# Layer 0's first four destination ranges by a matrix product on TensorE instead of scattered chunks, with the other groups unrolled

**Profile.** One profiled execution on the slowest core, in us unless ns is written; L12 is line 12 of the kernel. 1 busy time (PEld: TensorE's weight loads), 2 busy tenths in 40 slices (PEclk: granted clock), 3 DMA queues, 4 the chain that ended last, 5 costly groups with the idle time before them and its releaser, 6 DMA issues.

```text
span 4359.8 us, 58514 instructions
## 1 busy us (share of the span) xinstructions
PE 3172.9 (73%) x18391; PEld 2233.3 (51%) x18438; DVE 2210.5 (51%) x7818; ACT 1196.8 (27%) x2875; POOL 2798.2 (64%) x2530
## 2 busy tenths in 40 slices
PE   2877777767666666576996799777666767499976
PEld 2665555555454445464453455455555554355543
DVE  6877666667776776454223222532232237222239
ACT  1434444444444445453002200320000006100016
POOL 3778777778655555633774677037777754577765
PEclk9999898888888777777997799878888889699985
DMA  8676777777655566765784477254444424777743
GB/s 290 85 127 88 128 127 128 127 127 115 113 108 104 107 120 122 169 192 151 226 252 130 128 213 216 71 188 134 135 134 141 129 85 154 255 222 218 217 136 107
DMA packets 487676, 655.96 MB, mean 150 GB/s; under 512 B 80920, under 2 KB 430346, under 8 KB 482506
## 3 DMA queue, kind: packets, MB, share of 16 engines
q0 software_dynamic: 181152, 280.89, 34.1%
q1 hardware_dynamic: 306218, 371.32, 26.7%
HBM read 416.76 MB, written 235.25 MB: 150 GB/s over the span
## 4 chain that ended last, share of the span: by engine, by line
PE 31%; POOL 22%; DVE 16%; issue 15%; DMA 10%; ACT 3%; DVEq 2%; SPq 1%; POOLq 0%; ACTq 0%
POOL rows_buf L662 16%; PE PSA L693 12%; POOL A L1120 5%; DVE accT L1021 5%; DMA T<-S 3%; PE PSA L711 3%; PE PSA L467 3%; PE PSA L947 3%; DMA A<-rows_buf,big 3%; PE PSA L989 3%; PE PSA L927 3%; DVE big L975 1%; DVEq L1006 1%; PE PSA L997 1%; DVE stat L475 1%
## 5 line engine op out<-in xcount | busy, mean ns | idle before, releaser
L1120 POOL DMA_INDIRECT A<-rows_buf,big x782 | 1220.9, 1561 | 541.4 <-issue 370.5
L662 POOL DMA_INDIRECT rows_buf<-T,idx x840 | 796.0, 948 | 280.5 <-issue 262.3
L711 PE MATMUL PSA<-S,rows_buf 128*128 128x128 bf16 (+2 forms) x5736 | 586.7, 265 | 318.3 <-DMA rows_buf<-X,idx 204.7
L711 PEld LDWEIGHTS PSA<-S,rows_buf 128*128 128x128 bf16 (+2 forms) x5736 | 551.2, 154 | 384.5 <-issue 271.6
L762 DVE TENSOR_TENSOR accT<-PSA,accT 128x256 f32 (+2 forms) x342 | 129.1, 378 | 1188.2 <-PE PSA L711 1183.4
L662 POOL DMA_INDIRECT rows_buf<-X,idx x528 | 502.6, 952 | 313.5 <-issue 309.9
L1021 DVE TENSOR_TENSOR accT<-PSA,accT 128x784 f32 (+1 forms) x464 | 380.8, 821 | 229.4 <-PE PSA L989 152.3
L989 PE MATMUL PSA<-big 128*128 128x272 bf16 (+2 forms) x789 | 234.1, 366 | 358.2 <-DVE accT L1021 355.8
L947 PE MATMUL PSA<-XRS,rows_buf 128*128 128x256 f32 x1564 | 427.6, 423 | 7.1 <-DMA XRS<-in_xpad 5.6
L927 PE MATMUL PSA<-rows_buf,S 128*128 128x128 f32 x1564 | 286.8, 342 | 117.7 <-ACT S L913 117.7
L947 PEld LDWEIGHTS PSA<-XRS,rows_buf 128*128 128x128 f32 x1564 | 328.7, 222 | 52.5 <-issue 5.8
(11 more groups left out here) (224 smaller groups left out, 5658.9 us busy)
## 6 DMA issues: line engine op xcount, KB each, us to landing
XRS<-Ad SPq DMA_DIRECT2D x144, 512.0 KB
Ad<-accT SPq DMA_DIRECT2D x28, 1568.0 KB, 6.0
rows_buf<-Ad SPq DMA_DIRECT2D x72, 512.0 KB
XRS<-in_xpad SPq DMA_DIRECT2D x244, 128.0 KB, 2.7
A<-accT SPq DMA_DIRECT2D x4, 6272.0 KB
rows_buf<-A SPq DMA_DIRECT2D x48, 512.0 KB, 4.2
Awd<-accT SPq DMA_DIRECT2D x6, 3136.0 KB, 10.9
X<-rows_buf SPq DMA_DIRECT2D x144, 128.0 KB, 2.0
```

What stands on the lines that cost most here:

```text
L662: s_hg[i % RING].on(pool.indirect_dma_start(Gv(i % RING, j), None, table, bass.IndirectOffsetOnAxis(idx[:, c:c + 1], 0)), 16)
L711: last = pe.matmul(PS[i % 2][0:F, W * h:W * h + W], Gv(i % RING, j)[:, o:o + F], hits[:, i % SRING, j, :], start=j + part == 0, stop=j == ...
L1120: pool.indirect_dma_start(A, bass.IndirectOffsetOnAxis(tgt[:, c:c + 1], 0), G[:, g % RING, j, :], None, compute_op=ALU.add).then_inc(s_k[n ...
```

**Timings so far.**

| | before |
|---|---|
| median of 3 runs | 4368.79 us (4364.82 to 4371.36) |
| profiled execution, its own time | 4361.09 us |
| span of its trace | 4359.8 us |
| mean granted TensorE clock | 0.854 of full speed |
| PE busy | 3172.9 us (73%) |
| DVE busy | 2210.5 us (51%) |
| ACT busy | 1196.8 us (27%) |
| POOL busy | 2798.2 us (64%) |
| first and last scatter of layer 0 issued at | 89.5 and 1791.7 us |

**Task.**

```python
# layer 0, as it is called: reads rows at dst (sorted), adds them at src (random)
msgs = edge_weight[:, None] * x[dst]
agg = segment_sum(msgs, src, num_segments=6250)
x = layernorm(x + agg @ W.T)
# layers 1 to 3: sums at dst of rows read at src (layer 2 weighted by edge_weight)
```

**Patch.** The windows' bounds all become multiples of four, so that 28 windows now cover 524 chunks (before 544) in 444 units; the first 16 windows cover 404 (before 412), and the first 6 still 252. The first four windows are 208 chunks, 52 groups. Their chunks are no longer scattered: their blocks of `Awd`, already built, are loaded back in 49 tiles, turned by TensorE and multiplied with the windows' 128 rows of `x`, four products to a tile, and the result is stored as the fourth copy of `A`; three copies are left to the scatters. The remaining groups are unrolled as 143 steps, with the units of windows 0 to 5 and of later ones placed alternately; the one-hots of the next step's units stand between the evictions of this step's. The last group and whatever a window doesn't cover go through a loop of at least one pass that does one group at a time.

```diff
-        step = 4 if w % 4 == 0 or w == HWIN else 2 if c < 282 else 1
+        step = 4
+COPIES = 3
+XWIN = 4
+G0 = BND[XWIN] // CG
+NCOLD = NG - 1 - G0
+ORDER = [x for i in range(HWIN) for x in (i, HWIN + i)][:2 * HWIN - 1]
+ORDER += [w for w in range(NWIN) if w not in ORDER]
...
+def dense_step(t):
+    return DENSE0 + t * (NCOLD - 2 - DENSE0) // NT
...
+        def hot_degrees(i):
...
+            for j in range(CG):
+                last = pe.matmul(PS[3][:, 0:W], onesb[:, :], SuH[:, :, j], start=j == 0, stop=j == CG - 1)
...
+        def dense_load(t):
...
+            s_ld[t % 2].mark(("dense", t), sp.dma_start(Dn[t % 2][0:r, :, :],
+                                                        Awd[0:XWIN, 0:r, W * t:W * t + W].rearrange("w p s -> p w s")), 16)
...
+        def dense_turn(t, i):
...
+            for w in range(XWIN):
+                last = pe.transpose(PS[1][:, 128 * w:128 * w + r], Dn[t % 2][0:r, w, :], ident[0:r, 0:r])
...
+        def dense_product(t):
...
+            for w in range(XWIN):
+                last = pe.matmul(PS[3][0:r, 0:D], TT[t % 2][:, w, 0:r], xw[:, w, :], start=w == 0, stop=w == XWIN - 1)
...
+        def dense_store(t):
...
+            s_st[t % 2].mark(("dense", t), sp.dma_start(A[3 * AR + 128 * t:3 * AR + 128 * t + rows(t), :], HO[0:rows(t), t % 2, :]), 16)
...
+        def unit_out(u):
+            q = u.at - FIRST[u.w].at
+            if q % 8 == 0:
+                spread.offs = nc.values_load_multi_w_load_instructions(
...
-        with nc.Fori(0, R, engines=LOOP0):
...
-            for g in range(NG):
...
-                if g + 1 < NG:
-                    prepare(g + 1)
-                for u in us[0:1]:
+        for i in range(NCOLD):
+            us = units_of(i)
+            if i + 1 < NCOLD:
+                prepare(i + 1)
+            for u in us[0:1]:
+                unit_out(u)
+            degree_add(i)
+            if 1 <= i <= G0:
+                hot_degree_add(i - 1)
+            if i + 1 < G0:
+                hot_hits(i + 1)
+            following = units_of(i + 1)
+            for u in following[0:1]:
+                onehots(u)
+            for k in range(1, max(len(us), len(following))):
+                for u in us[k:k + 1]:
                     unit_out(u)
-                v.wait_ge(s_M, g + 1)
...
-                onehots(g + 1)
-                for u in us[1:]:
-                    unit_out(u)
+                for u in following[k:k + 1]:
+                    onehots(u)
...
+        with nc.Fori(0, M0, engines=LOOP0):
...
```

More of the change, by code:

```diff
@@ new lines, with __init__, natural_units @@
+class Unit:
+    def __init__(self, c, k, w, n):
+        self.c, self.k, self.w, self.n = c, k, w, n
+        self.hot = w < HWIN
+def natural_units():
+    us = []
+    for lo, hi, k, n in ((0, PAIR, 2, NS), (PAIR, HOTW, 1, NS), (HOTW, TWO, 2, US), (TWO, HOT, 1, US)):
+        for c in range(lo, hi, k):
+            us.append(Unit(c, k, next(w for w in range(NWIN) if c < BND[w + 1]), n))
+    for i, u in enumerate(us):
+        u.number = i
+    return us
+NATURAL = natural_units()
+UNITS = [u for w in ORDER for u in NATURAL if u.w == w]
@@ L69, in buffer_of, with unit_at @@
+NU = len(UNITS)
+NUW = sum(u.hot for u in UNITS)
+for i, u in enumerate(UNITS):
+    u.at = i
+    u.hots = sum(q.hot for q in UNITS[:i])
+    u.first = i == 0 or UNITS[i - 1].w != u.w
+    u.place = sum(q.k for q in UNITS[:i])
+FIRST = {w: next(u for u in UNITS if u.w == w) for w in range(NWIN)}
+FINAL = {w: [u for u in UNITS if u.w == w][-1] for w in range(NWIN)}
+TURN = {w: i for i, w in enumerate(ORDER)}
+def unit_at(p):
+    return next(u for u in UNITS if u.place + u.k > p)
 def buffer_of(w):
-    return w % 2 if w < HWIN else w % 4
+    return TURN[w] % 2 if TURN[w] < LASTHOT else (TURN[w] - LASTHOT) % 3
@@ L74, in user_before @@
 def user_before(w):
[L76 to L97, removed]
@@ L100, with cleared_at, place_units @@
-STEP = unit_steps()
-def units_of(g):
-    return [u for u in range(NU) if STEP[u] == g]
+    return max((p for p in range(NWIN) if TURN[p] < TURN[w] and buffer_of(p) == buffer_of(w)), key=TURN.get, default=None)
+def cleared_at(w, i):
+    return FINAL[w].step + 3 + i // 2
+def place_units(room):
+    cost = lambda u: 1.2 * u.k + 0.4
+    total, t, hot = sum(cost(u) for u in UNITS), 1.0, None
+    for w in ORDER:
+        before = user_before(w)
+        if before is not None:
+            t = max(t, cleared_at(before, 3) + 1)
+        if hot is not None and (w < HWIN or buffer_of(w) == 2):
+            t = max(t, cleared_at(hot, 2) + 1)
+        for u in UNITS:
+            if u.w == w:
+                u.step = int(t)
+                t += cost(u) * room / total
+        hot = w if w < HWIN else hot
+    return UNITS[-1].step
@@ L107, in rows, with units_of @@
+ROOM = NCOLD
+while place_units(ROOM) > NCOLD - 6:
+    ROOM -= 1
+DENSE0 = cleared_at(HWIN - 1, 3) + 1
+def dense_step(t):
+    return DENSE0 + t * (NCOLD - 2 - DENSE0) // NT
+def units_of(i):
+    return [u for u in UNITS if u.step == i]
 def rows(t):
@@ L116, in chunks, with taken @@
     return min(CG, NC - CG * g)
[L119 to L126, removed]
+def taken(k, i):
+    return sum(c % COPIES == k for c in range(CG * G0, CG * (G0 + i + 1)))
 class Count:
@@ L313, in build @@
     s_io.by(sp)
-    for k in range(CG):
+    for k in range(COPIES):
         s_zero[k].on(sp.dma_start(A[AR * k:AR * k + 6272, :].rearrange("(p r) d -> p (r d)", p=128), zeros[:, 0:49 * D]), 16)
@@ L320, in build @@
     red = Z.rearrange("p a b -> p (a b)")
-    mnB, mxB, mxN = (red[:, 256 * i:256 * i + NG] for i in range(3))
+    mnB = red[:, 0:NG]
     neg = red[:, 1024:1024 + NG * CG]
@@ L412, in build @@
         s_d.by(e)
-    R = nc.values_load(rnd[0:1, 0:1], engines=LOOP0, min_val=1, max_val=1 << 20,
-                       skip_runtime_bounds_check_because="worked out from the edges")
+    M0 = nc.values_load(ctl[0:1, 5:6], engines=LOOP0, min_val=1, max_val=1 << 24,
+                        skip_runtime_bounds_check_because="worked out from the edges")
     s_g = nc.alloc_semaphore("s_g")
@@ new lines, in dense_store, with window_out @@
+        def dense_store(t):
+            s_ca.of(sp, ("dense", t))
+            s_st[t % 2].mark(("dense", t), sp.dma_start(A[3 * AR + 128 * t:3 * AR + 128 * t + rows(t), :], HO[0:rows(t), t % 2, :]), 16)
+        def window_out(w):
+            if w < HWIN:
+                sp.wait_ge(s_aew, FINAL[w].hots + 1)
+                sp.dma_start(Awd[w, :, :], Aww).then_inc(s_aww, 16)
+            sp.wait_ge(s_ae, FINAL[w].at + 1)
+            if TURN[w] >= 2:
+                sp.wait_ge(s_aw[TURN[w] % 2], 16 * (TURN[w] // 2))
+            sp.dma_start(Ad[w, :, :], Aw[buffer_of(w)]).then_inc(s_aw[TURN[w] % 2], 16)
@@ new lines, in transfers, with source_rows @@
+        def transfers(p):
+            if p < NCOLD:
+                load_x(p)
+            for t in range(NT):
+                if dense_step(t) + 3 == p:
+                    dense_store(t)
+            for w in ORDER:
+                if FINAL[w].step + 1 == p:
+                    window_out(w)
+            if p == DENSE0 + 1:
+                load_dense_rows()
+            for t in range(NT):
+                if dense_step(t) + 1 == p:
+                    dense_load(t)
+        def source_rows(i):
+            if i >= 1:
+                pe.wait_ge(s_eq, i)
+            for j in range(CG):
+                c = CG * (G0 + i) + j
+                o = PS[0][:, 128 * j:128 * j + 128]
+                pe.matmul(o, srch[:, c:c + 1].broadcast_to([128, 128]), identb[:, :], start=True, stop=False)
+                last = pe.matmul(o, srcl[:, c:c + 1].broadcast_to([128, 128]), identb[:, :], start=False, stop=True)
+            last.then_inc(s_sr, 1)
@@ new lines, in prepare @@
+        def prepare(i):
+            g = G0 + i
+            if i >= 2:
+                v.wait_ge(s_M, i - 1)
+            v.tensor_tensor(Su[:, i % 2, :, :], iota4, cur16[:, g:g + 1, :].broadcast_to([128, W, CG]), ALU.is_equal).then_inc(s_su, 1)
+            v.wait_ge(s_sr, i + 1)
+            v.tensor_tensor(Eq[:, i % 2, :, :], PS[0].rearrange("p (j e) -> p j e", j=CG),
+                            srcf[:, g, :].unsqueeze(2).broadcast_to([128, CG, 128]), ALU.is_equal).then_inc(s_eq, 1)
+            v.wait_ge(s_eq, i + 1)
+            for j in range(CG):
+                last = v.tensor_tensor_reduce(out=junk[:, j, :], in0=Eq[:, i % 2, j, :], in1=lower[:, :], scale=1.0, scalar=0.0,
+                                              op0=ALU.mult, op1=ALU.add, accum_out=cnt[:, g, j:j + 1])
+            last.then_inc(s_cn, 1)
+            v.wait_ge(s_cn, 2 * i + 1)
+            v.scalar_tensor_tensor(cnt[:, g, :], cnt[:, g, :], 0.0, spare[:, g, :], ALU.is_gt, ALU.mult).then_inc(s_cn, 1)
+            v.wait_ge(s_cn, 2 * i + 2)
+            v.tensor_tensor(tgt[:, CG * g:CG * g + CG], cnt[:, g, :], srcA[:, g, :], ALU.add).then_inc(s_b, 1)
@@ new lines, in weigh, with routes @@
```

(272 more changed lines are left out.)

455 lines of the change are left out of this document (161 added, 294 removed).

**Forecast.** It took GpSimd's scatters and the windows' units to limit layer 0's loop by turns. Steps of 855 and 560 us plus 40 make 1455 instead of 1702; giving back 40 and 30 leaves about 175 saved: 4190 us, between 4040 and 4330.

**Effect.** Change in run time: +0.72%.

The changed kernel takes 4398.76 us (median of 9 runs, 4385.45 to 4406.17) against 4366.14 us for the kernel before beside it: ratio 1.0072, 95% interval 1.006 to 1.0084. It is slower, by some 33 us. The profiled execution took 4395.91 us, with a span of 4394.7 us and a mean granted clock of 0.850.

A forecast was written before the change was run, and what follows sets the result against it.

The forecast's parts named there:

- The first 92 of the 143 steps: Layer 0's loop: steps holding about three units instead of 1.75 take 9.3 us each, 855 us together.
- The term for the waits: First 92 steps of layer 0's loop: VectorE's waits raise a step from about 7.8 to 9.3 us.
- The last 51 steps: End of layer 0's loop: about four units plus a tile's four products and transposes, 11 us a step, 560 us together.
- The loop at 1455 us in all: Layer 0's loop takes about 1455 us instead of 1702, 247 us off.
- the register loads: VectorE's register loads in layer 0's loop, 2.5% of its chain, about double: 40 us.
- GpSimd would no longer set the pace: Layer 0's loop: 208 fewer scatters would save 468 us if GpSimd alone set the pace; it does not.
- The serial pass: After layer 0's unrolled steps: one serial pass and the chain before the sums give back about 40 us.
- The 48 more gathers: Later layers: 48 added gathers at 1.28 us each, perhaps half showing, give back 30 us.
- The way to the other side: Layer 0's loop: added work queues behind VectorE and TensorE, 12.5 us steps, loop 1790 us, kernel 4530 us; slower: 0.11.

**Why the prediction was wrong.**

The forecast was 4190 us, some 175 us faster; the kernel came out 33 us slower. The main cause: the loop of layer 0 became 51 us shorter instead of 247, because two pieces of the change were put in the engines' programs where an engine had to wait with other work behind it. One is TensorE's products that count the edges of the first four ranges (the hot degree products), which stood ahead of the products that make the scattered messages; the other is SyncE's loads of the tiles of `Awd`, which stood behind the stores of finished windows. With the hot degree products and VectorE's comparisons for them (the hits) moved behind the ready work of a step, and the tile loads ahead of the window stores, and nothing else changed, the loop took 1452.6 us instead of 1650.8 and the kernel 4200.06, 172 us less than the kernel before beside it (4372.12).

- The first 92 of the 143 steps (one step per group of four chunks) were put at 9.3 us: 7.8 us of VectorE's work and 1.5 for its waits. The term for the waits is the first step that failed. It was carried over from the old order, and the products and additions for the hot degrees were not named in the sum. VectorE's work was sized about right, 8.2 us a step. But in the 52 steps with hot degrees a step took 12.3 us, so the waits were 4.1 us and not 1.5; in the 40 without them it took 9.9, near the forecast. In the 52 steps TensorE waited for VectorE, 3.3 us at a time (146 us in 45 waits), with the message products behind it, and VectorE then waited 2.2 us at a time (100 us in 45) for what followed them. With the hot degree products and the hits moved, and nothing else, a step took 10.1 us with the same work on VectorE, and the loop lost 125 us.
- The clock seems to be part of that. In the step that was looked at, the message products behind the wait ran at a granted clock of 0.52. In that stretch they were busy 374 ns a record (145.13 us over 388) and 237 when moved (83.30 over 352), which, at eight records a step and 52 steps, is an estimate of 57 us, if all of it lies on the path. No run separates the clock from the order.
- The last 51 steps were put at 11 us with a tile's products, as a cost of TensorE. The product's size was about right (2.3 us of TensorE a tile: 111.5 us busy over 49 tiles, where some 3 was put); the load that feeds it was not in the sum. The steps with tiles took 11.9 us on average, and 12.5 in the stretch 1150 to 1450 us: TensorE waited 76 us, in 16 waits, for tile loads, all but one of them sent right behind a store that waits for a step's last eviction. Moving the loads ahead alone took that wait to 1.3 us, 73 us off the loop, and a step to 10.6. These steps also hold 3.2 units each (168 evictions in 52 steps), not the four that were put.
- The loop at 1455 us in all: with both moves it was 1452.6. So the work was sized about right and its order was the error. That the sum fits to 2 us is partly luck: by the mean steps of that run (10.2, 9.8 and 10.5 us) the first 92 steps come to an estimated 920 us where 855 was put, the other 51 to 535 where 560 was, and the register loads, put at 40 us beside them, were not measured apart.
- Of the 51 us that the loop did gain, the new window bounds may account for 31: in the kernel before they alone took 31 us off the loop. The forecast did not count that by itself.
- That GpSimd would no longer set the pace was right: in the stretch 150 to 750 us its scatters are busy 305 of 600 us.
- The serial pass that does the last group, put at 40 us: the gap between the last scatter and the first load of the sums grew by 31 us.
- The 48 more gathers in the later layers, put at 30 us since half of them would show: nearly all show. The part behind layer 0 grew by 56 us, and by 55.5 us in the kernel before when its window bounds alone were changed, 1.16 us a gather.
- The way to the other side that was named, steps of 12.5 us because the added work lines up behind VectorE and TensorE, gives nearly the steps that were measured with hot degrees and, from 1150 to 1450 us, with tiles. But the amount of added work is not the cause: the same work in another order took 10.2 and 10.5 us a step.

**What to carry to other kernels.**

When work is merged into a step that runs on several engines in program order, the sum of each engine's busy time is only a bound: write down, for every new instruction, what it waits for and which instructions stand behind it while it waits. Put a product that depends on another engine's late result behind the work that is ready, and a load that is needed soon ahead of a store that waits. When all engines are at two thirds or less and DMA is too, look for two engines that wait for each other in turns rather than for a busy one.

**What the runs showed of the hardware that was not expected.**

A short wait cost more than its length: behind 3.59 us of idle time TensorE was granted 0.52 of its clock and the eight records of message products took 3.51 us, against 1.89 us at clock 1.00 where they followed other products at once. The tiles' loads of 256 KB landed 6.7 us after their issue (median of the landings that the trace holds) in the changed kernel, where some stand right behind a window's store, and after 4.9 us when sent ahead of the stores.
